# A small GpSimd clear behind every tile write, and a ring of 24 slot rows on the input rows' memory

**Profile.** The page is one execution under the profiler, slowest core; times in us unless marked ns, Lnnn a source line. Parts: engine busy times, 40 slices in busy tenths (PEclk is TensorE's granted clock), DMA queues, the critical chain, the costliest instruction groups (busy, mean ns, idle before and its releaser), DMA issues.

```text
span 476.2 us, 13855 instructions
## 1 busy us (share of the span) xinstructions
PE 456.3 (96%) x3585; PEld 408.6 (86%) x3585; DVE 340.2 (71%) x1438; ACT 307.3 (65%) x942; POOL 269.5 (57%) x276
## 2 busy tenths in 40 slices
PE   8999999999999986999999999999999999999995
PEld 5677777777777664799999999999999999999995
DVE  6788787788786583678877766766676676677662
ACT  4566555555565542577777777777777777777773
POOL 3333676766676564557777555545257454554554
PEclk9999999999999998899999999999999999999998
DMA  7996334433233223224555453433156433333310
GB/s 208 382 290 175 80 100 96 98 97 89 75 73 75 52 69 76 63 61 143 148 136 144 133 156 111 120 109 86 40 144 173 123 104 107 104 102 101 96 34 11
DMA packets 50834, 54.60 MB, mean 115 GB/s; under 512 B 10249, under 2 KB 39474, under 8 KB 50760
## 3 DMA queue, kind: packets, MB, share of 16 engines
q1 hardware_dynamic: 42048, 35.14, 30.3%
q0 software_dynamic: 8240, 18.29, 11.0%
q10 hardware_dynamic: 472, 0.29, 0.2%
HBM read 33.56 MB, written 21.52 MB: 116 GB/s over the span
## 4 chain that ended last, share of the span: by engine, by line
PE 67%; DMA 15%; POOL 6%; issue 6%; DVE 5%; ACT 1%; POOLq 0%; SPq 0%; DVEq 0%
PE ps L757 27%; PE ps L742 26%; DMA slot_rows<-rrms_rows 10%; PE ps L648 5%; DMA rrms_rows<-powers 5%; PE ps L735 3%; POOL powers L476 3%; DVE agg_r L953 3%; POOL dispatched_rows L495 2%; PE ps L662 2%; POOL powers L484 1%; PE ps L612 1%; PE ps L622 1%; PE ps L572 0%; DVE sum_sq L940 0%
## 5 line engine op out<-in xcount | busy, mean ns | idle before, releaser
L879 ACT ACTIVATE gelu_t<-ps,block_w 128x128 f32<-128x128 f32 x568 | 162.1, 368 | 35.2 <-PE ps L742 35.0
L757 PE MATMUL ps<-experts,gelu_t 128*128 x1136 | 150.3, 275 | 0.4 <-ACT gelu_t L879 0.3
L742 PE MATMUL ps<-slot_t,block_w 128*128 128x128 f32 x1136 | 150.1, 275 | 0.5 <-ACT slot_t L873 0.5
L757 PEld LDWEIGHTS ps<-experts,gelu_t 128*128 128x128 f32 x1136 | 138.2, 192 | 0.8 <-issue 0.8
L742 PEld LDWEIGHTS ps<-slot_t,block_w 128*128 128x128 f32 x1136 | 138.1, 192 | 0.7 <-ACT slot_t L873 0.7
L495 POOL DMA_INDIRECT dispatched_rows<-payload,row_idx x80 | 79.4, 992 | 60.6 <-PE ps L648 31.2
L511 POOL DMA_INDIRECT out_y<-slot_rows x71 | 70.5, 993 | 64.0 <-DVE slot_rows L1252 50.6
L507 POOL DMA_INDIRECT forwarded_rows<-slot_rows x71 | 70.6, 994 | 47.3 <-DVE slot_rows L1238 36.3
L805 ACT ACTIVATE hidden<-ps,vec_cols 128x512 f32<-128x512 f32 x64 | 44.0, 687 | 52.4 <-PE ps L648 52.1
L1143 DVE COPY block_w<-experts 128x644 f32 x142 | 70.9, 499 | 1.2 <-issue 1.2
L648 PE MATMUL ps<-agg_r,w1b 128*128 128x512 f32 x128 | 61.6, 623 | 9.8 <-DVE agg_r L953 9.4
(11 more groups left out here) (152 smaller groups left out, 447.1 us busy)
## 6 DMA issues: line engine op xcount, KB each, us to landing
slot_rows<-forwarded_rows SPq DMA_DIRECT2D x63, 131.0 KB
slot_rows<-dispatched_rows SPq DMA_DIRECT2D x79, 67.0 KB
xs<-in_x SPq DMA_DIRECT2D x16, 256.0 KB, 6.0
xs_t<-in_x_t SPq DMA_DIRECT2D x16, 256.0 KB, 3.4
experts<-in_f_w SPq DMA_DIRECT2D x16, 256.0 KB, 5.4
slot_rows<-rrms_rows SPq DMA_DIRECT2D x13, 256.0 KB
adj_in<-in_adj_t SPq DMA_DIRECT2D x16, 128.0 KB, 4.9
dispatched_rows<-payload,row_idx POOLq DMA_INDIRECT x80, 3.6
```

The lines of the kernel that those rows point to most:

```text
L742: mm = pe.matmul(bank((2 * i + c // 2) % FH_BANKS, c % 2 * SLOTS, SLOTS), block_w[:, i % BLOCKS, c * P:(c + 1) * P], slot_t[:, i % 2, :], ...
L757: mm = pe.matmul(bank(Y_BANK + i % 2, 0, P), gelu_t[:, i % 2, c, :], experts[:, bass.ds(at + (OW2 + c * P), P)], start=(c == 0), stop=(c = ...
L879: act.activation(gelu_t[:, i % 2, c, :], ps[:, (2 * i + c // 2) % FH_BANKS, c % 2 * SLOTS:(c % 2 + 1) * SLOTS], ACT.Gelu, bias=block_w[:, ...
```

**Timings so far.**

- median of 3 runs: 479.83 us (479.19 to 480.9)
- the profiled execution's own time: 478.2 us
- its span: 476.2 us
- TensorE matmul busy: 456.3 us (96%)
- VectorE busy: 340.2 us (71%)
- ScalarE busy: 307.3 us (65%)
- GpSimd busy: 269.5 us (57%)

**Computes.**

```python
x = x + gnn(layernorm(x), adj)     # adj @ x, 128->512, rmsnorm, silu, 512->128
x = x + ffn(layernorm(x))          # below

gate_logits = xf @ Wg + bg                         # 8 experts
top_w, top_i = jax.lax.top_k(gate_logits, 2)
top_w = jax.nn.softmax(top_w, axis=-1)
w_dense = jnp.sum(jax.nn.one_hot(top_i, E, dtype=xf.dtype) * top_w[..., None], axis=1)
for e in range(E):
    h = jax.nn.gelu(xf @ W1[e] + b1[e], approximate=False)
    out = out + w_dense[:, e:e + 1] * (h @ W2[e] + b2[e])
```

**Patch.**

`RING` goes from 16 to 24, and `slot_rows` becomes a view of `xs`, the input rows of the graph stage. `rrms_all` gets a tile of its own. The semaphores of the adjacency and transposed loads are reused round their rings. GpSimd executes a memset of one partition and 320 elements behind each tile's write. The load condition below is in the kernel as before, and its two branches meet at `RING`.

```diff
-RING = 16
+RING = 24
+PAUSE = 320
...
-        slot_rows = sb("slot_rows", [P, RING, FWD])
+        slot_rows = xs[:].rearrange("p t d -> p (t d)")[:, 0:RING * FWD].rearrange("p (r w) -> p r w", r=RING)
+        pause_row = sb("pause_row", [1, PAUSE])
...
-        rrms_all = slot_rows[:, 8:12, :].rearrange("p r w -> p (r w)")[:, 0:GROUP]
+        rrms_all = sb("rrms_all", [P, GROUP])
...
-        adj_loaded = [sem(f"adj_loaded{g}") for g in range(G)]
-        xt_loaded = [sem(f"xt_loaded{g}") for g in range(G)]
+        adj_loaded = [sem(f"adj_loaded{r}") for r in range(ADJ_RING)]
+        xt_loaded = [sem(f"xt_loaded{r}") for r in range(XT_RING)]
...
+        paused = sem("paused")
...
+            def pause(i):
+
+                after(pool, paused, i)
+                pool.memset(pause_row[:], 0.0).then_inc(paused, 1)
+
...
                 if 0 <= (i - RING) // 4 < SECOND_GROUPS * JT - (G - SECONDS_FROM) and i % 4 == RING % 4:
                     second(G - SECONDS_FROM + (i - RING) // 4)
                 write_tile(i)
+                pause(i)
...
-                act.wait_ge(xt_loaded[g], 16)
+                act.wait_ge(xt_loaded[g % XT_RING], 16 * (g // XT_RING + 1))
...
-                dve.wait_ge(adj_loaded[g], 16)
+                dve.wait_ge(adj_loaded[g % ADJ_RING], 16 * (g // ADJ_RING + 1))
```

More of the change, by code:

```diff
@@ L327, in load_adj @@
             def load_adj(g):
-                sp.dma_start(adj_in[:, g % ADJ_RING, :, :], adj_t[:, cols(g), :]).then_inc(adj_loaded[g], 16)
+                sp.dma_start(adj_in[:, g % ADJ_RING, :, :], adj_t[:, cols(g), :]).then_inc(adj_loaded[g % ADJ_RING], 16)
             def load_xt(g):
                 sp.dma_start(xs_t[:, g % XT_RING, :],
-                             x_t[:, g * GROUP:(g + 1) * GROUP]).then_inc(xt_loaded[g], 16)
+                             x_t[:, g * GROUP:(g + 1) * GROUP]).then_inc(xt_loaded[g % XT_RING], 16)
             load_x(0)
@@ L360, in spread @@
                 sp.wait_ge(rrms_stored, 16 * (g - SPREAD_FROM + 1))
-                sp.dma_start(rrms_all, rrms_rows[g % 2:g % 2 + 1, :].to_broadcast([P, GROUP])).then_inc(rrms_spread, 16)
+                sp.dma_start(rrms_all[:], rrms_rows[g % 2:g % 2 + 1, :].to_broadcast([P, GROUP])).then_inc(rrms_spread, 16)
             for g in range(XT_RING, G):
@@ L954, in scale_agg @@
                                       agg[:, g % 3, :].rearrange("p (j q) -> p j q", j=JT),
-                                      rrms_all.rearrange("p (q j) -> p j q", j=JT),
+                                      rrms_all[:].rearrange("p (q j) -> p j q", j=JT),
                                       ALU.mult).then_inc(agg_r_ready, 1)
```

**Predicted.** The prediction took TensorE to bound the expert stage from 220 us and GpSimd the end. Weighing 1.4 us more against 0.8 us earlier gave about +0.4 us on 479.83, so 480.2 us, range 478.5 to 482.8.

**Effect.** New time over old: 1.0248, so slower.

The kernel took 491.98 us (median, 489.7 to 495.22) against 480.12 us for the kernel before on the same chips: a ratio of 1.0248, 95% interval 1.022 to 1.0275. The forecast of 480.2 us was missed by 11.8 us. The profiled execution took 489.74 us and its span is 487.9 us, 11.7 us more than before.

The account below looks back on a forecast made before the run.

Parts of the forecast that it names:

- The long drain: Closing barrier: no drain term was forecast; the deeper ring only starts loads earlier, with no slot-row wait to remove.
- The price of a clear: GpSimd, behind each of 142 writes: one memset takes 0.35 us, hidden by 0.92 us idle per tile in steady state.
- 71 writes of 1.6 us end near 336 us, just inside the last first-choice write: GpSimd's starting backlog, with 7 dispatches of 1.28 us, drains before the write at 338.5 us, so TensorE should not wait.
- a backlog that reaches the turn: Turn to second choices: slower case, TensorE stops for a few microseconds; slower by over 0.3% had chance 0.30.
- the small term: Kernel's end: 3.31 us gap stays, 1.4 us more, or falls elsewhere, last write 0.8 us earlier; weighed about +0.4 us.
- the bound of the steady stage: Expert stage from 220 us: TensorE busy every microsecond of the windows up to 460 us, 1.90 us per tile.
- the new memory and the reused load semaphores: Rows' new place gives no engine less work; adjacency and transposed-row semaphores count the same loads.

**Why the prediction was wrong.**

Two costs of about the same size make the 12 us. GpSimd's drain in the closing barrier became 7.1 us longer, which came with the ring depth of 24 and not with the clears. The clears kept GpSimd behind, so that TensorE lost 4.5 us where the second choices begin. By the times on one chip the ring depth cost 6.0 us (485.2 us without any clear against 479.2 us for the kernel before) and 141 clears another 7.2 us (492.4 us); the changed kernel itself, timed apart from these, took 11.9 us more than the kernel before. The forecast had the first cost at nothing and took the second for avoided.

**The long drain: a term that the forecast put at nothing.** It took the deeper ring for harmless, since no wait on slot rows stood before the matmuls, and it followed the end of the kernel only to GpSimd's last write. But GpSimd's drain in the closing barrier ends 9.1 us after its last work in the changed kernel, against 2.0 us before. With the ring of 24 and without a single clear the drain was as long. With the ring at 16, on the new memory, the kernel took 477.6 us against 477.2 us, and the drain was back at 2.0 us. The constant 24 also moves other things. A run that used 24 places but left everything else as for 16 took 481.9 us against 481.2 us, with the short drain. A run with 24 rows whose loads waited for the write 16 tiles earlier kept the long drain (485.4 us against 479.5 us), and so did one that also signalled only 16 semaphores (487.3 us against 479.5 us). What is left is the three late second-choice dispatches, which the constant moves 8 tiles later in GpSimd's order, or 16 more waits in the load queue. Shown is that the 7 us come with these; which of the two, and what GpSimd does in that time, stays open. That the dispatches are the only ones of the two in GpSimd's own stream speaks for them, but that is an argument and no measurement.

**The price of a clear: right alone, wrong beside VectorE.** The forecast gave each clear 0.35 us, from a memset of 128x262 of 322 ns, and a backlogged write 1.6 us in all. Alone, the clear did take 0.35 us, and write, clear and gap together 1.50 us. Where it began behind VectorE's block copy it took up to 0.77 us, always 0.3 us of it after the copy's end, and the mean over 142 was 0.589 us. The cycle of write, clear and gap was then up to 1.90 us, exactly a tile. So the step "71 writes of 1.6 us end near 336 us, just inside the last first-choice write" failed: without the 7 dispatches of 1.28 us between them, the first-choice writes followed each other every 1.75 us on average. In two long stretches, 283 to 303 us and 311 to 339 us, GpSimd was locked to the rhythm of the tiles at 1.83 to 1.90 us a write and kept most of its lag. The last first-choice write started at 344.55 us instead of 338.45 us, and VectorE waited 4.55 us for the loads behind it. TensorE executed 40 matmuls fewer in the 40 us around the turn, 4.5 us' worth. The forecast had named a backlog that reaches the turn as a way to a slower kernel, for a few microseconds. Two runs show that long clears make this loss: without clears, and with clears of 16 elements (0.10 us alone), that window had its 361 matmuls. All clears but the last one cost 7.15 us (492.4 us against 485.2 us), 3.9 us of it at the turn and 2.2 us in writes behind the last matmul, by the profiles. No run had the clears with a ring of 16, so it is not shown whether the turn would lose as much there.

That the clear waits for the whole copy is shown by where it ends: 88 clears of 320 elements that began behind a copy ended 0.29 to 0.31 us after it, and 13 clears of 16 elements 0.03 to 0.06 us after it. The other order exists as well: three copies that began 0.01 us behind a clear took 0.70 to 0.73 us instead of 0.49 us. A long copy alone is no sign of a clear, though, as one that met only writes took 0.76 us in the kernel without clears. The Trainium skill, in "SBUF — State Buffer", section "SBUF: two separate sides", says that VectorE in a two-port performance mode and GpSimd lock a shared port pair for a whole instruction, so that whichever starts second is blocked fully. The trace agrees in its times, for both orders. No run removed the copy or changed its mode, so that the port pair is the reason is not shown here.

**The tail: the small term was fair.** The forecast said that the 3.31 us gap before the fifth write from the end might go, and with it 0.8 us. In the changed kernel it is gone; the last write starts 1.8 us after the last matmul's end, against 2.3 us. It did not matter beside the drain. In all eleven profiles the gap of 3.31 us and the short drain come together, and so do no gap and the long drain; whether one is the other put off is not known.

**What held:** TensorE stayed the bound of the steady stage at 361 matmuls in 40 us and a granted clock of 1.00, and the new memory and the reused load semaphores cost nothing.

**What to carry to other kernels.**

An engine with slack may lose all of it to a small instruction if that instruction can wait out a neighbour's. Add that wait to its price (here 0.35 us became up to 0.77 us). If the cycle then reaches the period of the loop (here 1.90 us), a backlog is hardly made up, and it surfaces at the next place that needs the last result. A constant such as a ring's depth often sits in other conditions too; list what it moves before calling it neutral, and look at the closing barrier as a stage of its own.

**What the runs showed that was not expected.**

- GpSimd's closing drain had two lengths and nothing between: 2.0 us after its last work in four programs, 9.1 us in seven, whether the last work was a write or a clear, and with 0, 1, 141 or 142 clears. The last write had landed about 1.5 us after its end in both kinds.
- A clear of one partition with 320 elements took 0.35 us, about as much as 128 partitions with 262 elements (0.32 us); with 16 elements it took 0.10 us.
- The same clear took 0.63 to 0.77 us when it began behind VectorE's copy, and ended 0.3 us after the copy each time. Where the clear was 0.01 us ahead, it took 0.37 us and the copy 0.70 us instead of 0.49 us:

```profile
304.05 0.37 POOL L510 MEMSET pause_row<- 1x320 f32 x1
304.06 0.70 DVE L1154 COPY block_w<-experts 128x644 f32 x1
```
